# Self-attention and gated attention: four pairs of batches of different age in one step, and another order on every engine

## What was changed

Nothing is computed differently. Every operation gets a function of its own, and a step becomes `step(p0, p1, p2, p3)`: pair `p0` is quantised and gets its self-attention scores; `p1`, one older, goes through softmax, output projection, residual and layer norm; `p2` through gate, chosen head, scores and exponentials of the gated attention; `p3` through its last part. There are 11 steps as before, five of them in the loop. The order of operations is new on PE, ACT and DVE; the turned keys of the gated attention get a semaphore of their own (`kT`). The diff, cut (ACT's and DVE's new orders stand below it in short form):

```diff
 def weigh_pe(nc, pe, S, i, out, pT, vbd):
 
     pe.wait_ge(S.vbd, at(i, 1, 1))
+    pe.wait_ge(S.pTe, at(i, NC, NC))
     for l in range(HS // 2):
         m = head_pair(l)
-        if l % 4 == 0:
-            pe.wait_ge(S.pTe, at(i, NC, l // 4 + 1))
         for b in range(2):
             last = nc.tensor.matmul(out[b * SQ:(b + 1) * SQ, m * VB:(m + 1) * VB],
...
+def maxima_dve(nc, dve, S, i, scores, st):
 
     dve.wait_ge(S.smm, at(i, 1, 1))
     nc.vector.tensor_reduce(st[:, 0, :], scores.rearrange("p (h k) -> p h k", k=SQ), AX.X, ALU.max).then_inc(S.smax, 1)
+
+
+def shift_dve(nc, dve, S, i, scores, shifted, st):
+
     dve.wait_ge(S.smax, at(i, 1, 1))
     dve.wait_ge(S.pT, at(i, NC, 0))
     nc.vector.tensor_tensor(shifted.rearrange("p (h k) -> p h k", k=SQ), scores.rearrange("p (h k) -> p h k", k=SQ),
                             over(st[:, 0, :], SQ), ALU.subtract).then_inc(S.sub, 1)
...
 
-            step(None, None, None, 0)
-            step(0, None, None, 1)
-            step(1, 0, None, 2)
+            step(0, None, None, None)
+            step(1, 0, None, None)
+            step(2, 1, 0, None)
             with eng.Fori(0, NPAIR - 3) as i:
-                step(i + 2, i + 1, i, i + 3)
-            step(NPAIR - 1, NPAIR - 2, NPAIR - 3, None)
-            step(None, NPAIR - 1, NPAIR - 2, None)
-            step(None, None, NPAIR - 1, None)
+                step(i + 3, i + 2, i + 1, i)
+            step(None, NPAIR - 1, NPAIR - 2, NPAIR - 3)
+            step(None, None, NPAIR - 1, NPAIR - 2)
+            step(None, None, None, NPAIR - 1)
...
+            def turn_quantised(a):
+                pe.wait_ge(A.q8, at(a, 1, 1))
+                pe.wait_ge(A.oTe, at(a, 1, 0))
+                for n in range(2 * NC):
+                    last = nc.tensor.transpose(bf[:, n * P:(n + 1) * P], r8[:, n * P:(n + 1) * P], T.identb[:, :])
+                last.then_inc(A.T, 1)
...
+            def attention_scores(a):
+                pe.wait_ge(A.qT, at(a, 1, 1))
+                pe.wait_ge(A.kbd, at(a, 1, 1))
+                pe.wait_ge(AS.pTe, at(a, NC, 0))
+                scores_pe(nc, pe, AS, W.passed, att_scores, q8T, lambda c: k8bd[:, c, :, :])
...
+            def gates_and_heads(f):
+                pe.wait_ge(G.lnTe, at(f, 1, 1))
+                product(ffn_gate, lambda k: wgT[:, k, :])
+                pe.wait_ge(GS.pTe, at(f, NC, 0))
+                product(psK[:, 0, :], lambda k: wT[:, k, 0:2 * DIM])
+                product(psK[:, 1, 0:DIM], lambda k: wT[:, k, 2 * DIM:3 * DIM])
+
+            def turn_queries(f):
+                pe.wait_ge(G.q, at(f, 1, 1))
+                pe.wait_ge(G.gsub, at(f, 1, 1))
+                for n in range(NC):
+                    last = nc.tensor.transpose(ffn_T[:, n * P:(n + 1) * P], q2[:, n * P:(n + 1) * P], T.ident[:, :])
+                last.then_inc(G.T, 1)
+
...
+            def turn_keys(f):
+                pe.wait_ge(G.krep, at(f, 1, 1))
+                pe.wait_ge(G.qT, at(f, 1, 1))
+                nc.tensor.transpose(ffn_T[:, NC * P:(NC + 1) * P], krep[:, :, :].rearrange("p h d -> p (h d)"), T.ident[:, :]).then_inc(G.kT, 1)
+
+            def feed_scores(f):
+                pe.wait_ge(G.krep, at(f, 1, 1))
+                alone(pe, W.passed)
+                for r in range(2):
+                    rows = slice(r * ROW, (r + 1) * ROW)
+                    for b in range(2):
+                        nc.tensor.matmul(ffn_scores[b * SQ:(b + 1) * SQ, r, :], T.identb[rows, rows],
+                                         maskb[rows, :].unsqueeze(1).broadcast_to([SQ, HH, SQ]), start=True, stop=False)
+                pe.wait_ge(G.kbd, at(f, 1, 1))
+                scores_pe(nc, pe, GS, W.passed, ffn_scores, q2T, lambda c: k2bd[:, :, :], False)
...
+            def step(p0, p1, p2, p3):
+                if p2 is not None:
+                    gates_and_heads(p2)
+                if p1 is not None:
+                    transpose_pe(nc, pe, T, AS, p1, att_scores, prob)
+                if p2 is not None:
+                    turn_queries(p2)
+                if p3 is not None:
+                    weigh_pe(nc, pe, GS, p3, ffn_pv, pT2, lambda b, m: vbd2[:, b, :])
+                if p2 is not None:
+                    turn_keys(p2)
+                if p1 is not None:
+                    weigh_pe(nc, pe, AS, p1, att_pv, pT, lambda b, m: vbd[:, b, m, :])
+                if p2 is not None:
+                    feed_scores(p2)
+                if p1 is not None:
+                    turn_output(p1)
+                if p0 is not None:
+                    turn_quantised(p0)
+                if p1 is not None:
+                    project_output(p1)
+                if p0 is not None:
+                    duplicate_values(p0)
+                if p2 is not None:
+                    transpose_pe(nc, pe, T, GS, p2, ffn_scores, prob2)
+                if p0 is not None:
+                    attention_scores(p0)
+                if p1 is not None:
+                    turn_normed(p1)
+                if p2 is not None:
+                    duplicate_selected(p2)
...
+            def quantised(a):
+                dve.wait_ge(A.sum, at(a, 1, 1))
+                dve.wait_ge(A.dup, at(a, 1, 0))
                 nc.vector.tensor_tensor(r8[:, :], u[:, :], e[:, :], ALU.subtract).then_inc(A.q8, 1)
...
```

More of the change, by code:

```diff
@@ L1365 @@
 ATT_SEMS = "u expo magic sum q8 T qT kbd dup o oT oTe proj x3"
-FFN_SEMS = ("stats moments centred lnT lnTe mm gmax cand first ind gsub gexp gsum gtop q kvw kvs vtop krep T "
+FFN_SEMS = ("stats moments centred lnT lnTe mm gmax cand first ind gsub gexp gsum gtop q kvw kvs vtop krep T kT "
             "qT kbd dup y")
@@ L1408, in weigh_pe, with transposed_act @@
     last.then_inc(S.pv, 1)
[L1411 to L1417, removed]
+def transposed_act(nc, act, S, i, c, dst, src):
+    act.wait_ge(S.pT, at(i, NC, c + 1))
+    nc.scalar.activation(dst[:, 4 * c:4 * c + 4, :].rearrange("p m n -> p (m n)"), src[:, c, :], ACT.Copy).then_inc(S.pTe, 1)
+def maxima_dve(nc, dve, S, i, scores, st):
     dve.wait_ge(S.smm, at(i, 1, 1))
     nc.vector.tensor_reduce(st[:, 0, :], scores.rearrange("p (h k) -> p h k", k=SQ), AX.X, ALU.max).then_inc(S.smax, 1)
+def shift_dve(nc, dve, S, i, scores, shifted, st):
     dve.wait_ge(S.smax, at(i, 1, 1))
@@ L1424, in softmax_dve, with inverse_dve @@
                             over(st[:, 0, :], SQ), ALU.subtract).then_inc(S.sub, 1)
-def values_and_inverse_dve(nc, dve, S, i, pv, st):
+def inverse_dve(nc, dve, S, i, pv, st):
     pv = pv.rearrange("p (m j) -> p m j", j=VB)
@@ L1431, in values_and_inverse_dve, with values_of @@
     nc.vector.reciprocal(st[:, 1, :].rearrange("p (m h) -> p m h", h=2), pv[:, :, 2 * DS:VB]).then_inc(S.inv, 1)
-    dve.wait_ge(S.inv, at(i, 1, 1))
-    return pv[:, :, 0:2 * DS].rearrange("p m (h d) -> p m h d", d=DS), over(st[:, 1, :].rearrange("p (m h) -> p m h", h=2), DS)
+def values_of(pv):
+    return pv.rearrange("p (m j) -> p m j", j=VB)[:, :, 0:2 * DS].rearrange("p m (h d) -> p m h d", d=DS)
 def self_attentions(nc, T, psum, dram):
@@ L1499, in _ @@
             nc.tensor.matmul(psM[:, P:P + 3], T.ones[0:3, :], most[:, :], start=True, stop=True).then_inc(W.amall, 1)
[L1501 to L1567, removed]
@@ new lines, in turn_quantised, with duplicate_values @@
+            def turn_quantised(a):
[4 more added lines that the diff above has]
+                last.then_inc(A.T, 1)
+            def duplicate_values(a):
+                pe.wait_ge(A.x3, at(a, 1, 0))
+                for b in range(2):
+                    last = nc.tensor.matmul(psM[:, b * DIM:(b + 1) * DIM], selb[:, b, :, :].rearrange("p c k -> p (c k)"),
+                                            r8[:, 2 * DIM:3 * DIM], start=True, stop=True)
+                last.then_inc(A.dup, 1)
@@ new lines, in attention_scores, with turn_output @@
+            def attention_scores(a):
[3 more added lines that the diff above has]
+                scores_pe(nc, pe, AS, W.passed, att_scores, q8T, lambda c: k8bd[:, c, :, :])
+            def turn_output(a):
+                pe.wait_ge(A.o, at(a, 1, 1))
+                for k in range(WC):
+                    last = nc.tensor.transpose(psT[:, k * P:(k + 1) * P], o[:, k * P:(k + 1) * P], T.ident[:, :])
+                last.then_inc(A.oT, 1)
@@ new lines, in project_output, with turn_normed @@
+            def project_output(a):
+                pe.wait_ge(A.oTe, at(a, 1, 1))
+                for k in range(WC):
+                    last = nc.tensor.matmul(att_proj, oT[:, k, :], wout[:, k, :], start=(k == 0), stop=(k == WC - 1))
+                last.then_inc(A.proj, 1)
+            def turn_normed(f):
+                pe.wait_ge(G.centred, at(f, 1, 1))
+                for k in range(WC):
+                    last = nc.tensor.transpose(ffn_lnT[:, k * P:(k + 1) * P], xn[:, k, :], T.ident[:, :])
+                last.then_inc(G.lnT, 1)
@@ new lines, in duplicate_selected @@
+            def duplicate_selected(f):
```

(195 more changed lines are left out.)

94 lines of the change are left out of this document (1 added, 93 removed).

## The computation

```python
x = x + _L0_xattn_ref(_layernorm(x), ctx_1024, ...)      # cross-attention to the context
x = x + _L0_attn_ref(_layernorm(x), W_qkv, W_out, b_out) # self-attention, 16 heads of 16, q/k/v rounded to fp8
x = x + _L0_ffn_ref(_layernorm(x), W_gate, W_qkv)
# _L0_attn_ref: q, k, v = split(x @ W_qkv); q8, k8, v8 = act_quant(...) by the largest entry of all
#   attn = softmax(q8 k8^T * scales / sqrt(16)); out = (attn v8) * v_scale; return out @ W_out + b_out
# _L0_ffn_ref: gating = softmax(x @ W_gate.T); the head with the largest gate gives the k and v for all heads
#   att = causal softmax(q k_shared^T / sqrt(16)); y = att v_shared (v times the gate)
```

## Baseline

| | us |
|---|---|
| time, median of 3 runs | 1632.03 (1631.08 to 1635.18) |
| the profiled execution: its own time | 1633.5 |
| the profiled execution: span | 1631.8 |
| busy over the whole span | PE 1478.4, DVE 1308.6, ACT 1161.7, POOL 942.0 |
| the touched stage: begins, ends (place in the span) | about 1404.4, 1631.8 |

### Its profile

How to read it: one execution, slowest core, us unless ns; L and a number is a source line. 1 busy time by engine, 2 the same in 40 slices (tenths; PEclk the granted TensorE clock), 3 DMA queues, 4 the chain that set the end, 5 groups by cost and what they waited for, 6 DMA issues and landing times. The chain is left out here.

```text
span 1631.8 us, 29308 instructions
## 1 busy us (share of the span) xinstructions
PE 1478.4 (91%) x6176; PEld 997.1 (61%) x6176; DVE 1308.6 (80%) x2125; ACT 1161.7 (71%) x4831; POOL 942.0 (58%) x1474
## 2 busy tenths in 40 slices
PE   5997999999999999999999999999999697466766
PEld 4664666666666666666666666666666475344444
DVE  6787889888998988899898889989898566445564
ACT  5886788878787877878887888888887553334442
POOL 4003778878887887888788787878787400000000
PEclk9998999999999999999999999999999898668778
DMA  3000000000000000000000000000000200000000
GB/s 135 28 1 1 1 21 1 21 2 21 7 15 22 1 21 2 21 9 13 22 1 21 2 21 10 11 22 1 21 1 22 86 0 0 1 0 7 6 3 11
DMA packets 9817, 25.04 MB, mean 15 GB/s; under 512 B 736, under 2 KB 6144, under 8 KB 9520
## 3 DMA queue, kind: packets, MB, share of 16 engines
q1 hardware_dynamic: 9648, 23.49, 3.9%
HBM read 22.44 MB, written 1.05 MB: 14 GB/s over the span
## 5 line engine op out<-in xcount | busy, mean ns | idle before, releaser
L710 PE MATMUL psK<-wkh,c_cTh 128*124 128x512 f32 x832 | 509.9, 613 | 6.1 <-DVE c_prod L901 3.7
L901 DVE TENSOR_TENSOR c_prod<-psK,c_c 124x512 f32<-124x512 f32 x624 | 427.6, 685 | 65.8 <-PE psK L710 62.3
L1060 POOL TENSOR_TENSOR c_acc<-c_acc,c_prob 123x1024 f32<-123x1024 f32 (+1 forms) x192 | 459.2, 2392 | 0.6 <-ACT c_prob L803 0.4
L730 PE MATMUL psO<-c_prob,raw 123*128 123x512 f32 (+1 forms) x832 | 424.8, 591 | 0.0
L710 PE MATMUL psK<-wkl,c_cTh 128*124 128x512 f32 x832 | 329.1, 396 | 0.0
L918 DVE TENSOR_TENSOR c_prob<-psS,c_ss 124x512 f32<-124x512 f32 x416 | 287.1, 690 | 51.7 <-PE psS L721 34.0
L797 ACT ACTIVATE c_unused<-c_prod 124x128 f32<-124x128 f32 x832 | 247.5, 299 | 112.0 <-DVE c_prod L901 112.0
L803 ACT ACTIVATE c_prob<-c_prob,shift 124x1024 f32<-124x1024 f32 x208 | 239.0, 1149 | 59.4 <-DVE c_prob L918 48.7
L908 DVE TENSOR_REDUCE c_ss<-c_prod 124x8 f32<-124x1024 f32 x208 | 253.8, 1220 | 7.2
L789 ACT ACTIVATE c_unused<-psK 124x128 f32<-124x128 f32 x832 | 218.8, 277 | 52.9 <-PE psK L710 37.1
L710 PEld LDWEIGHTS psK<-wkh,c_cTh 128*124 128x124 f32 x832 | 154.6, 186 | 143.6 <-issue 88.6
(11 more groups left out here) (306 smaller groups left out, 2397.5 us busy)
## 6 DMA issues: line engine op xcount, KB each, us to landing
raw<-in_ctx SPq DMA_DIRECT2D x16, 799.5 KB
raw<-in_L_xattn_Wq SPq DMA_DIRECT2D x3, 512.0 KB, 9.4
xs<-in_x SPq DMA_DIRECT2D x1, 1024.0 KB, 5.8
big<-in_L_xattn_Wk SPq DMA_DIRECT2D x1, 1024.0 KB, 8.7
qkv<-in_L_xattn_Wo SPq DMA_DIRECT2D x1, 1024.0 KB, 6.1
out<-s_y SPq DMA_DIRECT2D x8, 128.0 KB, 1.7
raw<-in_L_xattn_Wv SPq DMA_DIRECT2D x1, 832.0 KB, 4.4
big<-in_L_ffn_W_qkv SPq DMA_DIRECT2D x1, 768.0 KB, 12.6
```

What stands on the lines that cost most here:

```text
L710: last = nc.tensor.matmul(psK[0:ROWS, c % 2, :], x[:, slot, :], w[:, cols], start=(n == 0), stop=(n == len(terms) - 1))
L730: nc.tensor.matmul(psO[:, half, :], raw[0:rows, b, tile, :], prob[0:rows, probs(v), half * BANK:(half + 1) * BANK], start=(tile == 0), sto ...
L901: nc.vector.tensor_tensor(prod[:, k % 2, c - GRAM, :].rearrange("p (h c) -> p h c", c=CD), psK[0:ROWS, c % 2, :].rearrange("p (h c) -> p h ...
L1060: nc.gpsimd.tensor_tensor(acc[0:rows, batch % 2, :], acc[0:rows, batch % 2, :], prob[0:rows, probs(s), :], ALU.add).then_inc(S.acc, 1)
```

## On the chip

Faster: a run takes 4.2% less time than it did.

| | before | after |
|---|---|---|
| time, median us | 1631.55 (1630.24 to 1635.18) | 1563.8 (1561.85 to 1565.36) |
| ratio, 95% interval | | 0.9581 (0.956 to 0.9602) |
| profiled span | 1631.8 | 1560.5 |
| the stage begins | 1404.44 | 1400.79 |
| residual of the first pair, of the last pair | 1430.13, 1604.4 | 1424.77, 1533.8 |

The kernel gained 67.8 us by the medians. In the two profiled executions the difference is 71.3: 65.2 lie in the seven steps between the residuals, 1.7 in the filling and 0.7 in the draining of the stage, and 3.7 lie ahead of the stage, in code that the change doesn't touch. The eight executions profiled for this study begin the stage at 1400.8 to 1405.6, so those 3.7 are taken as spread between executions.

The account below looks back on a forecast made before the run. The prediction took no engine as the bound, but one chain through TensorE, VectorE and ScalarE. Steps of 19.5 instead of 25.0 us save 7 x 5.5 = 38.5, the tail 5: 1632 - 44 = 1588 us, range 1573 to 1607 (8 in 10).

Parts of the forecast that it names:

- The quantising leaves the chain: Between key blocks and output: probabilities' copy, next pair's rescale and four quantising operations leave the chain, 5.3 us a step.
- The layer norm follows the projection at once: After the output projection: old pair's transposes and value blocks no longer hold the layer norm; 4.3 us becomes 2.5, saving 1.8.
- The step of 19.5 us: One output projection to the next in the touched stage: predicted to fall from 25.0 to 19.5 us.
- The sum: Chain time per step: 25.0 - 5.3 - 1.8 + 1.6 = 19.5 us; the 1.6 is gated scores 1.1 plus q8/k8 turns 0.5.
- TensorE's own work: TensorE's busy time per step in the touched stage, 26.4/40 x 25.0 = 16.5 us, which the predicted step had to exceed.
- Seven intervals and a shorter tail: Between eight projections, 7 x 5.5 = 38.5 us saved; after the last, 5 us more, as its layer norm follows at once.
- The way to the other side: Waits on residual and PSUM bank psT line up, nothing overlaps: step 26 us, time near 1637; slower overall given 0.02.

## Afterwards

### Why the prediction was right in direction and wrong in size

The forecast was 1588 us, 1573 to 1607; the kernel took 1563.8, against 1631.55 before. The new order is the main cause of the gain. With TensorE's work in the new kernel lengthened by 2.9 us a step, so that the head products and the projection took about as long as before, the time was 1580.5 us against 1634.7 for the kernel before on the same chip: 54.2 us of the 68 stay. The remaining 14 to 17 us (by ratios 0.9666 - 0.9581 of 1631.55, by medians 1580.5 - 1563.8) come from TensorE's shorter times at the higher clock, which the denser order brought. As the repeats put back 2.9 of 4.4 us, the clock's share may be larger and the order's smaller than this.

The same split shows in the step, in both orders (us):

| | TensorE slower | TensorE faster |
|---|---|---|
| old order | 24.9 (the kernel before) | 23.3 (with ten idle products a step, clock 0.95) |
| new order | 17.5 (with repeated products) | 15.6 (the kernel after, clock 1.00) |

The order is worth 7.4 and 7.7 us a step, the clock 1.6 and 1.9.

**The quantising leaves the chain: right in the main.** The forecast took 5.3 us a step off for copy, rescale and quantising. In the old order with only these moved (the copy left in place), the time fell by 22.3 us, from 1634.7 to 1612.4, and the step from 24.9 to 22.0; 3.1 us had been expected of that kernel. The copy was not tried alone. In the kernel after three of the four quantising operations stand ahead of the chosen head, and it starts 0.7 us after the head products' end.

**The layer norm follows the projection at once: right.** The forecast took off 1.8 us. What had held it was ScalarE's queue. In the kernel before, the variance (L109) was ready at 1533.9, and its logarithm (L115) started at 1536.1, behind key blocks, copies and value blocks that ScalarE worked through with 0.2 us of idle time for TensorE's transposes:

```profile
1533.72 0.15 DVE L109 TENSOR_SCALAR s_lx<-s_mv 128x1 f32<-128x1 f32 x1
...
1536.11 0.21 ACT L115 ACTIVATE s_lx<-s_lx 128x1 f32<-128x1 f32 x1
```

With the quantising moved as above, and the root put ahead of copies and value blocks in the old order, the time fell by another 12 to 13 us, to 1599.6, and the step from 22.0 to 20.5. The Trainium skill, "PSUM — Partial Sum Buffer", Engine vs sequencer instructions, says that the queues of ScalarE and VectorE are strictly first in, first out; the trace agrees with those 2.2 us.

**The step of 19.5 us: this is what failed.** Measured are 15.6. The sum took every TensorE time from a trace in which the granted clock was 0.77 to 0.79, and kept it although the forecast itself made that engine denser. It also called 16.5 us TensorE's own work. At the clock of 1.00 that the new order holds, the same instructions take 12.9 us. That is one half of the miss of 3.9 us: with the longer products in the new order the step was 17.5, so 1.9 us of it go with TensorE's times. The other 2.0 are work that the sum had put one behind the other and that ran side by side. In that run the way from the scores' end to the projection's end took 3.1 us, where the sum had 4.5, and from there to the root's start 1.7, where it had 2.5. The pieces, as the forecast's sum had them and as one step of the kernel after shows them (us):

| piece | in the sum | after |
|---|---|---|
| root to normed latents | 1.4 | 1.5 |
| turn, gate, heads, to the chosen head's start | 6.0 | 5.05 |
| chosen head to repeated keys | 2.0 | 2.0 |
| keys' turn and blocks, to the scores' start | 2.1 | 1.7 |
| gated scores | 1.1 | 1.1 |
| to the end of the output projection | 4.5 | 2.2 |
| projection's end to the root's start | 2.5 | 1.9 |
| sum | 19.6 | 15.4 |

The largest error is in the sixth line. The projection took 1.08 us instead of 2.09. VectorE's inverse and output (0.75 us) ran before and beside TensorE's gated scores, where the sum had them behind the scores. The timeline of the kernel after shows both:

```profile
1484.33 0.26 DVE L1433 RECIPROCAL s_st<-psO 128x16 f32<-128x16 f32 x1 [0.45 <-PE psO L1405]
...
1484.55 1.09 PE L1384 MATMUL psK<-s_k2bd,s_q2T 64*64 64x256 f32 x16
1484.62 0.48 DVE L1765 SCALAR_TENSOR_TENSOR s_o<-psO,s_sc,s_st 128x256 f32<-128x256 f32 x1
...
1486.79 1.08 PE L1535 MATMUL psM<-wout,s_oT 128*128 128x256 f32 x4
```

In the second line of the table the head products took 2.85 us instead of 4.52, but they ended at 1480.15 and the chosen head began at 1480.84, behind VectorE's and ScalarE's other work; so 0.7 us of it was lost again.

**Seven intervals and a shorter tail.** The forecast had 38.5 us for seven intervals and 5 for the tail. Measured: 7 x 9.3 = 65.2 in the profiled executions, and 0.7 from the last residual to the end. So the 5 us of the tail failed too, in the other direction. The last pair's layer norm did come sooner (3.0 us from the residual's start to the normed latents' end, 4.4 before), but the rest took 23.7 us against 23.1: the last pair still goes alone through gate, heads, scores, softmax and output, its head products took 4.6 us in both kernels, and the granted clock from the last residual to the end was 0.66 against 0.81 before.

**The way to the other side**, in the forecast, was that the residual and the shared bank `psT` would line all waits up and make the step 26 us. The step of 15.6 us rules that out: of the waits named, TensorE's for the residual, ahead of the duplicated values, was 0.8 us a step.

**The clock.** In the old order alone, ten products a step that nobody reads raised the granted clock from 0.79 to 0.95 and took 17.2 us off. The Trainium skill, "TensorE: Matmul & The Clock Gate", HAM oscillation, tells of a matmul kernel whose waits for transferred data bring this clock down again and again, and whose loop, put in another order, keeps it up. Here the waits are for other engines; the two orders agree with it in direction, at 0.79 and 1.00.

What stays open: of the 54 us that the order keeps, 34 are shown by two moves in the old order (quantising, root). The other 20 (54.2 - 34.4), among them the gated scores ahead of the output's turn, the gated probabilities turned later and the maxima taken a step early, were not tried one by one. Those two moves were measured at a clock of 0.82 to 0.84 and the 54 at 1.00, so part of the 20 may be the clock's again. Six idle products a step on top of the two moves gained nothing (1600.5 us against 1599.6), and left the clock at 0.82, so what the moves bring at the high clock is not shown.

### What to carry to other kernels

When a change fills an engine's gaps, read that engine's times at the clock that the denser stretch will have, and take the floor from there too: here the floor was 12.9 us and not 16.5. In a pipeline of several engines, look in each in-order queue for long operations that stand ahead of a short one on the chain; moving the logarithm and exponential of a 128x1 tile ahead of two groups of copies, with the copy that follows from them, was worth 12 to 13 us. An engine that is busy for 90% of a step and fills the chain of waits need not set it; take work away from it before believing it. Here VectorE was busy for 14.0 of 15.5 us; with two of its operations left out it was 13.4, and the time was 1563.9 us against 1563.8, as a branch on ScalarE within 0.1 us of the same length took over.

### What the runs showed of the hardware

Idle products raised the clock in one case and not in another: ten a step took the old order from 0.79 to 0.95, while six a step, with the quantising and the root moved, left it at 0.82 with and without them (one profiled execution each). There the clock fell from 1.00 to 0.50 around waits of 1.44 and 0.86 us with operations of 0.33 to 0.52 us between them, and the sixteen instructions of the gated scores went from 1.09 to 1.98 us.

Transposes follow the clock as well: eight 128x128 float32 transposes of the gated probabilities took 1.91 us in a step of the kernel before, at a granted clock of 0.50, and 1.09 in the kernel after, at 1.00.
